# Regrouping the second layer's query tiles around the forty graph tiles of its attention

## The edit

Query 3 moves ahead of the units, so that four queries stand there, and query 1 takes the banks of the turned rows. The other six run in three pairs over twelve units each, with halves of matmuls at units 0, 2, 6 and 7 of the twelve, squares at 5 and 10, both roots at 11, both normalisings at 12, the turns after 13 and 14 and the stores at 15 and 16. The pair of roots 2 and 3 comes at unit 1. The semaphore of the reciprocals is split off from that of the small sums.

```diff
@@ -2123,6 +2123,13 @@
                                  op1=ALU.mult).then_inc(self.weights, 1)
 
 
+QUERY_AT = tuple(12 * j + r for j in range(3) for r in (0, 2, 6, 7))
+SQUARE_AT = tuple(12 * j + r for j in range(3) for r in (5, 10))
+ROOT_AT, NORMAL_AT = tuple(12 * j + 11 for j in range(3)), tuple(12 * j + 12 for j in range(3))
+TURN_AT = tuple(12 * j + r for j in range(3) for r in (13, 14))
+STORE_AT = tuple(12 * j + r for j in range(3) for r in (15, 16) if 12 * j + r < HEADS1 * NT)
+
+
 def attention(nc, k, a, hx, AS8, RUN, W, kvS, W2, GT):
 
 
@@ -2138,9 +2145,9 @@
     heads, width = HEADS1, HID // HEADS1
     parts, span, nt = 2, N // 2, NT // 2
     FEATURES, PAIR, TURN = 4, 4, 6
-    kv_turned, kv_kept, queries, squared, bare, stats, aggregated, small, rooted, normal, turned, stored = (
+    kv_turned, kv_kept, queries, squared, bare, stats, aggregated, small, rooted, upturned, normal, turned, stored = (
         k.sem(f"query_{n}") for n in ("kv_turned", "kv_kept", "made", "squared", "bare", "stats", "aggr", "small", "rooted",
-                                      "normal", "turned", "stored"))
+                                      "upturned", "normal", "turned", "stored"))
     affine, proj_weights, projected, added = (k.sem(f"proj_{n}") for n in ("affine", "weights", "made", "added"))
     biases, taken, cols, inverted, rows, opened, normed, related = (
         k.sem(f"gat1_{n}") for n in ("biases", "taken", "cols", "inverted", "rows", "opened", "normed", "related"))
@@ -2162,7 +2169,8 @@
         g1 = Arms(nc, k, "arms1", heads, AS8[:, :, 0:heads], AS8[:, :, heads:2 * heads], RUN, R, SB, P1, P2, ctx)
         AS2, hx2 = sb("AS2", [PT, NT, 2]), hx[:].rearrange("p t h d -> p t (h d)")[:, :, 0:HID + 1]
         g2 = Arms(nc, k, "arms2", 1, AS2[:, :, 0:1], AS2[:, :, 1:2], RUN, R, SB, P1, P2, ctx)
-        pair, last = k.PS[0:PT, PAIR:PAIR + 2, 0:HALF], k.PS[0:PT, 6:8, 0:HALF]
+        place = lambda q: TURN if q == 1 else PAIR
+        pair, last = lambda q: k.PS[0:PT, place(q):place(q) + 2, 0:HALF], k.PS[0:PT, 6:8, 0:HALF]
         ACC = k.PS[0:width + 1, 0:3, :]
         with nc.Block() as block:
             @block.sync
@@ -2201,11 +2209,13 @@
                     if h == 0:
                         if q == 0:
                             pe.wait_ge(k.query_weights, 16)
+                        elif q == 1:
+                            pe.wait_ge(g1.most, heads)
                         else:
-                            pe.wait_ge(squared, q)
-                            pe.wait_ge(bare, q)
+                            pe.wait_ge(squared, q if q > 2 else 1)
+                            pe.wait_ge(bare, q if q > 2 else 1)
                     for c in range(KD):
-                        mm = pe.matmul(k.PS[0:PT, PAIR + h, 0:HALF], k.FT[:, c, q * PT:(q + 1) * PT],
+                        mm = pe.matmul(k.PS[0:PT, place(q) + h, 0:HALF], k.FT[:, c, q * PT:(q + 1) * PT],
                                        W[:, c, h * HALF:(h + 1) * HALF], start=(c == 0), stop=(c == KD - 1))
                     if h:
                         mm.then_inc(queries, 1)
@@ -2213,7 +2223,7 @@
                 def turn(q):
                     pe.wait_ge(normal, q + 1)
                     if q == 0:
-                        pe.wait_ge(kv_kept, 1)
+                        pe.wait_ge(bare, 2)
                     else:
                         pe.wait_ge(stored, q)
                     for c in range(KD):
@@ -2263,19 +2273,20 @@
                 query(2, 0)
                 query(2, 1)
                 turn(0)
+                query(3, 0)
+                turn(1)
+                query(3, 1)
                 pe.wait_ge(g1.row, 3)
                 for h in range(heads):
                     for t in range(NT):
                         u = h * NT + t
                         unit(h, t)
-                        if u in (0, 1):
-                            turn(1 + u)
-                        if u % 5 == 2 and u < 35:
-                            query(3 + u // 5, 0)
-                        if u % 5 == 4 and u < 35:
-                            query(3 + u // 5, 1)
-                        if u % 5 == 3 and u >= 8:
-                            turn(3 + (u - 8) // 5)
+                        if u in (2, 3):
+                            turn(u)
+                        if u in QUERY_AT:
+                            query(4 + QUERY_AT.index(u) // 2, QUERY_AT.index(u) % 2)
+                        if u in TURN_AT:
+                            turn(4 + TURN_AT.index(u))
                 project(0, 0)
                 project(0, 1)
                 pe.wait_ge(taken, heads)
@@ -2344,11 +2355,11 @@
                     act.wait_ge(queries, q + 1)
                     if q >= 2:
                         act.wait_ge(turned, q - 1)
-                    act.activation(halves(A[:, q % 2, :]), pair, ACT.Square, accum_out=ss[:, q:q + 1]).then_inc(squared, 1)
+                    act.activation(halves(A[:, q % 2, :]), pair(q), ACT.Square, accum_out=ss[:, q:q + 1]).then_inc(squared, 1)
 
                 def root(q):
                     act.wait_ge(aggregated, q + 1)
-                    act.wait_ge(small, 2 * q + 1)
+                    act.wait_ge(small, q + 1)
                     act.activation(std[:, q:q + 1], mv[:, q, 1:2], ACT.Sqrt, bias=ss[:, q:q + 1]).then_inc(rooted, 1)
 
                 def store(q):
@@ -2374,14 +2385,14 @@
                     act.activation(GT[at:at + width, h // 2, :], tmp, ACT.Relu, bias=bc[:, h:h + 1]).then_inc(related, 1)
 
                 square(0)
+                square(1)
                 root(0)
-                square(1)
                 root(1)
-                square(2)
-                root(2)
                 act.wait_ge(affine, 32)
                 act.wait_ge(biases, 16)
                 store(0)
+                square(2)
+                store(1)
                 for h in range(heads):
                     for t in range(NT):
                         u = h * NT + t
@@ -2390,14 +2401,20 @@
                             take(h - 1)
                             if h >= 2:
                                 finish(h - 2)
-                        if u in (2, 3):
-                            store(u - 1)
-                        if u % 5 == 1 and u >= 6:
-                            square(3 + (u - 6) // 5)
-                        if u % 5 == 2 and u >= 7:
-                            root(3 + (u - 7) // 5)
-                        if u % 5 == 0 and u >= 10:
-                            store(3 + (u - 10) // 5)
+                        if u == 0:
+                            square(3)
+                        if u == 1:
+                            root(2)
+                            root(3)
+                        if u in (4, 5):
+                            store(u - 2)
+                        if u in SQUARE_AT:
+                            square(4 + SQUARE_AT.index(u))
+                        if u in ROOT_AT:
+                            root(4 + 2 * ROOT_AT.index(u))
+                            root(5 + 2 * ROOT_AT.index(u))
+                        if u in STORE_AT:
+                            store(4 + STORE_AT.index(u))
                 take(heads - 1)
                 store(NT - 1)
                 finish(heads - 2)
@@ -2424,7 +2441,7 @@
                 def bare_rows(q):
 
                     dve.wait_ge(squared, q + 1)
-                    dve.tensor_tensor(halves(A[:, q % 2, :]), pair, halves(kvB[:]), ALU.mult).then_inc(bare, 1)
+                    dve.tensor_tensor(halves(A[:, q % 2, :]), pair(q), halves(kvB[:]), ALU.mult).then_inc(bare, 1)
                     dve.tensor_scalar(ss[:, q:q + 1], ss[:, q:q + 1], 1e-24, LN_EPS, ALU.max, ALU.mult).then_inc(small, 1)
                     dve.wait_ge(bare, q + 1)
                     for h in range(2):
@@ -2434,8 +2451,8 @@
 
                 def normalise(q):
                     dve.wait_ge(rooted, q + 1)
-                    dve.reciprocal(std[:, q:q + 1], std[:, q:q + 1]).then_inc(small, 1)
-                    dve.wait_ge(small, 2 * q + 2)
+                    dve.reciprocal(std[:, q:q + 1], std[:, q:q + 1]).then_inc(upturned, 1)
+                    dve.wait_ge(upturned, q + 1)
                     dve.wait_ge(aggregated, q + 1)
                     dve.tensor_scalar(A[:, q % 2, :], A[:, q % 2, :], mv[:, q, 0:1], std[:, q:q + 1],
                                       ALU.subtract, ALU.mult).then_inc(normal, 1)
@@ -2490,12 +2507,11 @@
                 g1.bend(dve)
                 bare_rows(0)
                 g1.take_rows(dve)
+                bare_rows(1)
                 normalise(0)
-                bare_rows(1)
                 normalise(1)
                 dve.wait_ge(turned, 1)
                 bare_rows(2)
-                normalise(2)
                 for h in range(heads):
                     for t in range(NT):
                         u = h * NT + t
@@ -2504,10 +2520,17 @@
                             invert(h - 1)
```

(15 more changed lines are left out.)

## The computation

```python
def _L1_mix_ref(x, w_qkv, w_proj, ln_in_g, ln_in_b, ln_out_g, ln_out_b):
    h = _layernorm(x, ln_in_g, ln_in_b)
    q, k, v = jnp.split(h @ w_qkv, 3, axis=-1)
    phi_q = _l2norm(q)                              # a row divided by its length
    phi_k = _l2norm(k)
    kv = jnp.sum(phi_k * v, axis=1)
    attn = phi_q * kv[:, None, :]
    return _layernorm(attn, ln_out_g, ln_out_b) @ w_proj

def gat_conv(x, src, dst, W, a_src, a_dst, bias, heads):
    h = (x @ W).reshape(n, heads, -1)
    e = leaky_relu(alpha_s[src] + alpha_d[dst])
    e = exp(e - segment_max(e, dst)[dst])
    alpha = e / (segment_sum(e, dst)[dst] + 1e-16)
    return segment_sum(h[src] * alpha[:, :, None], dst).reshape(n, -1) + bias
```

## Baseline

| | |
|---|---|
| time, median of three runs | 1880.17 us (1879.84 to 1881.79) |
| the profiled execution | 1879.53 us, span 1877.8 us |
| TensorE, VectorE, ScalarE busy in the whole span | 1615.8, 954.2, 671.1 us |
| stretch of the forty units | 1312 to 1500 us from the span's start |
| TensorE, VectorE, ScalarE busy in that stretch | 157.54, 140.08, 151.34 of 188 us |
| granted TensorE clock in that stretch | 0.93 of full speed |

### One profiled run, no edit

One profiled execution on the slowest core, in us unless ns is written; L12 is line 12 of the kernel. 1 busy time (PEld: TensorE's weight loads), 2 busy tenths in 40 slices (PEclk: granted clock), 3 DMA queues, 4 the chain that ended last, 5 costly groups with the idle time before them and its releaser, 6 DMA issues. The chain is left out here.

```text
span 1877.8 us, 18998 instructions
## 1 busy us (share of the span) xinstructions
PE 1615.8 (86%) x6310; PEld 995.0 (53%) x6311; DVE 954.2 (51%) x1896; ACT 671.1 (36%) x1255; POOL 362.7 (19%) x308
## 2 busy tenths in 40 slices
PE   3969999689899999499997299997888799977698
PEld 2646666456565555266664166654444366635464
DVE  6635555698994222311121267664777644546123
ACT  2445555564332111011111033322788733222111
POOL 0578775000000000144432000000000000000354
PEclk9989999899999999599999699998999899978799
DMA  6210001200302332844442811112010100055554
GB/s 157 51 34 2 2 2 4 67 1 1 82 1 70 111 105 67 251 115 128 122 131 72 240 49 34 33 51 58 27 34 7 58 7 28 0 180 159 163 169 129
DMA packets 91318, 141.00 MB, mean 75 GB/s; under 512 B 49481, under 2 KB 61757, under 8 KB 90989
## 3 DMA queue, kind: packets, MB, share of 16 engines
q1 hardware_dynamic: 56326, 92.33, 17.0%
q0 software_dynamic: 34912, 47.66, 9.9%
HBM read 109.35 MB, written 34.10 MB: 76 GB/s over the span
## 5 line engine op out<-in xcount | busy, mean ns | idle before, releaser
L1572 POOL DMA_INDIRECT moe_ring<-normal_rows,LT x40 | 48.6, 1214 | 1175.6 <-DVE LT L1515 1127.5
L272 POOL DMA_INDIRECT edge_list<-KEY,EPOS x160 | 196.7, 1229 | 114.0 <-issue 57.0
L1634 PE MATMUL PS<-moe_W,moe_ring 128*125 x480 | 166.6, 498 | 3.0 <-ACT moe_ring L1696 3.0
L1656 PE MATMUL PS<-moe_W,moe_ring 128*125 x480 | 161.7, 487 | 2.2 <-ACT moe_ring L1706 2.1
L339 PE MATMUL PS<-dst_hot,src_hot 125*125 125x500 bf16 (+1 forms) x630 | 125.0, 357 | 19.7 <-DVE dst_hot L467 19.7
L806 PE MATMUL PS<-XN_layer,gcn_block 125*125 125x384 f32 x400 | 134.8, 494 | 0.0
L2231 PE MATMUL PS<-attention_P,hx 125*65 125x500 f32 (+1 forms) x240 | 98.9, 556 | 34.7 <-DVE attention_P L2122 34.6
L1634 PEld LDWEIGHTS PS<-moe_W,moe_ring 128*125 128x125 f32 x480 | 89.1, 193 | 60.7 <-issue 8.7
L1754 DVE TENSOR_TENSOR moe_ring<-PS,moe_ring 125x768 f32<-125x768 f32 x40 | 38.3, 957 | 160.9 <-PE PS L1656 160.9
L1656 PEld LDWEIGHTS PS<-moe_W,moe_ring 128*125 128x125 f32 x480 | 87.0, 188 | 57.4 <-issue 2.8
L339 PEld LDWEIGHTS PS<-dst_hot,src_hot 125*125 125x125 bf16 x630 | 84.1, 143 | 61.4 <-DVE dst_hot L467 23.4
(11 more groups left out here) (358 smaller groups left out, 2860.9 us busy)
## 6 DMA issues: line engine op xcount, KB each, us to landing
moe_W<-in_L_ffn_w_fc SPq DMA_DIRECT2D x8, 1152.0 KB, 7.9
moe_W<-in_L_ffn_w_proj SPq DMA_DIRECT2D x8, 1152.0 KB, 13.9
moe_W<-in_L_ffn_W SPq DMA_DIRECT2D x8, 1152.0 KB, 11.0
normal_rows<-moe_rt_Z SPq DMA_DIRECT2D x20, 336.0 KB
front_YG<-y_rows SPq DMA_DIRECT2D x10, 672.0 KB
attention_arms<-arms_rows SPq DMA_DIRECT2D x10, 546.9 KB
mixer_W<-in_L_mix_w_qkv SPq DMA_DIRECT2D x2, 2304.0 KB, 12.4
X<-in_x SPq DMA_DIRECT2D x5, 672.0 KB
```

Of the source, the lines that this page charges most:

```text
L272: pool.indirect_dma_start(out=k.edge_list, out_offset=bass.IndirectOffsetOnAxis(ap=k.EPOS[:, c:c + 1], axis=0), in_=k.KEY[:, c:c + 1], in_ ...
L1634: mm = pe.matmul(k.PS[0:PT, 2 + j % 2, 0:F0], XT[:, c, :], W1[:, bass.ds(e, 1), c, :].rearrange("p o n -> p (o n)"), start=(c == 0), stop= ...
L1656: mm = pe.matmul(k.PS[0:PT, 5 + h, 0:HALF], GT[:, c, :], W2[:, bass.ds(e, 1), c, h * HALF:(h + 1) * HALF].rearrange("p o n -> p (o n)"), s ...
```

## Expected

It took no engine to fill the forty tiles' 187 us, the time going where one engine holds up the next. Gains of 8 to 9 us less 5 to 6 us given back left some 3 us: 1877.5 us, range 1869 to 1885 us.

## Timing with the edit

Run time stayed within half a per cent, up by 0.40%.

The changed kernel takes 1887.74 us (median of 8 runs, 1885.16 to 1888.42), the kernel before 1879.91 us beside it (8 runs). The ratio is 1.0040, with a 95% interval of 1.0031 to 1.0049: slower by about 7.5 us.

What follows compares the result with a forecast made beforehand.

Steps and rivals of the forecast that it cites:

- Three of seven double table loads go, and VectorE gets 4 to 5 us: In the forty-tile loop, fewer roots spare 7.7 us of ScalarE table loads, of which VectorE feels 4 to 5 us.
- where I had put some 2 us: At tile 11, the double root meets the copying of the first head's sums, a loss of some 2 us.
- One query fewer in the units gives about 4 us: In the loop, two half queries of TensorE at 4.04 us and one store's wait go, gaining about 4 us.
- The units start 1.5 us later, and the fourth query's statistics and the double root add about 2 us: First exponential 1.5 us later through work ahead of the loop; statistics and double root on tiles 0 and 1, about 2 us.
- The second turn waits for the first store, and the two stores hold up VectorE by 4 and 2 us: In each group of twelve, the paired stores hold up VectorE 4 and 2 us, as the single ones did.
- That leaves some 3 us: Over the first attention, 5 to 6 us given back from 8 to 9 us gained leaves some 3 us.
- The rival that I named, TensorE's clock: In the tiles, four more slow stretches after idling, 1.5 us each, make it 1884 us; slower by over 0.2%: chance 0.27.

## Afterwards

### Why the prediction was wrong

I forecast a gain of some 3 us, 1877.5 us with a range to 1885; it took 1887.74 us, 0.40% more than the kernel before beside it. The main cause of the loss is TensorE's granted clock. The six queries in pairs leave TensorE longer idle stretches than the seven did singly (behind unit 0, up to 4.3 us ahead of a slow unit, before up to 3.0 us), and it then runs at the lower of its two levels, 1.2 in place of 2.4 GHz: a unit's matmuls take up to 4.4 us and not 2.3. Over the forty units these matmuls took 116.7 us instead of 106.8 us, at a granted clock of 0.87 instead of 0.93, and VectorE and ScalarE came to wait for TensorE. With three matmuls that nobody reads put into each of some idle stretches of both kernels, and ten ahead of the units, the difference fell from 0.40% to 0.13% (1873.82 against 1871.51 us), and inside the units from 5.8 to 0.7 us.

Point by point:

- Three of seven double table loads go, and VectorE gets 4 to 5 us: right in the count, smaller in the waits. The loads ahead of roots fell from 7 to 4. VectorE's visible waits at roots fell only from 11.0 to 8.9 us, because a double root also meets the copying of a head's sums: 4.8 us at unit 12, where I had put some 2 us. With the roots put apart again the changed kernel took 3 to 4 us more, though the intervals of the two just meet.
- One query fewer in the units gives about 4 us: near. With four queries ahead and the other six singly, the units took 177.3 us instead of 180.45. That kernel has as many stores inside the units as the one before, so the saved store is not in this number.
- The units start 1.5 us later, and the fourth query's statistics and the double root add about 2 us: the first came out as 1.97 us, and as 3.3 us in another kernel with the same head. The second was not measured by itself.
- The second turn waits for the first store, and the two stores hold up VectorE by 4 and 2 us: near, 4.8 and 3.7 us in the first pair, 5.0 and 2.3 us in the second. All waits at stores together fell from 24.6 to 18.9 us.
- That leaves some 3 us: this step failed. The sum had terms for VectorE and ScalarE alone and took it that TensorE keeps up with them. VectorE's waits at roots and stores did fall, by 7.8 us together, but it waited 12.0 us at four places for exponentials held up by a late unit of TensorE, behind a full buffer or behind a head's sums. Before the change no such wait stood inside the units; there a late unit was felt only through the turns and stores behind it.
- The rival that I named, TensorE's clock, was the one that came true, but I gave it four more slow stretches at 1.5 us, 6 us in all. There were five more (eleven units above 2.6 us instead of six). The records show 9.9 us more in the units' matmuls, and filling the idle time gave the changed kernel 11.7 us of the total (0.62%) and the kernel before 6.6 us (0.35%). Such slow units stood in the rows of the kernel before already; a schedule with other gaps was bound to change their number, and that belonged into the sum, not into its rival.

The clock explains most of the loss against the kernel before, but not all of the way from a gain of 3 us to a loss of 7.5 us. With the filling and a clock of 1.00 VectorE still waited 5.6 us for late units in the changed kernel, in the kernel before not at all. How much of that is the order of TensorE's work and how much the filling itself stays open. That the query half after unit 6 of each twelve has a part in such waits is shown: with five sixths of it left out they fell from 12.0 to 4.1 us at an unchanged clock of 0.87.

The 0.13% that is left between the two filled kernels is not clear of noise: their intervals overlap. In their traces the changed one starts its units 4.3 us later, is 0.7 us longer inside them and 3.2 us shorter behind them; this was only read, not tested. My own first explanation, that the two query halves after units 6 and 7 of each twelve make a burst, fell as the whole cause: cutting the half that stands alone after unit 2 gave back 7.0 us, cutting one of the burst 9.0 us.

The Trainium skill (TensorE: Matmul & The Clock Gate, "HAM oscillation — how this bites in real kernels") tells of a kernel in which waits for transfers between bursts of matmuls throttle TensorE again at each burst. Here the waits are for other engines, and the traces agree: 0.87, 0.93 and 1.00 of the clock for the same units, by what stands between them.

The other page that bears on it is the Trainium skill's ScalarE: Activation LUTs, section "Table sets: the hidden batching unit", which advises grouping calls by table set. The 3 to 4 us that the pairing of roots gained agree with it, as far as they are clear of the noise.

### What to carry to other kernels

Where three engines hand tiles on to one another and none is full, a schedule that spares one engine work can cost more by leaving TensorE longer gaps: read the granted clock of the stretch and the length of the same matmuls before and after, and give TensorE a term of its own in the sum. Before regrouping, try a few unread matmuls in its gaps, shorter than the gaps: here they gained 0.35% on the kernel before and 0.62% on the changed one. And look at what is left behind the loop: with the last store inside it, the next stage's matmuls started at once in the one trace that shows it.

### What the runs showed of the hardware that was not expected

Matmuls that nobody reads made both kernels faster: three of 384 columns (2.1 us) at ten places and ten ahead of the first unit took the changed kernel from 1.0040 to 0.9978 of the kernel before, with the clock of the stretch at 1.00. Too many took the gain away again: six at each place (4.03 us) left the kernel before where it was and the changed one at 1.0015.

TensorE did not need to be without a gap: with 2.25 us of idle left ahead of unit 12, that unit ran at the full clock (2.31 us). In the kernel before, with 2.30 us of idle ahead of it and no filling, it took 3.85 us.

Moving the last store into the units was worth 6.5 us by one trace, more than any term of gain in the prediction, though it was not tested by itself: with four queries ahead and the others singly, the next stage's first features came 17.8 us after the last sums were taken, 24.3 us in the kernel before, and that kernel took 1871.64 us.
